# The layer norms' Newton rounds as two-tensor operations on GpSimd, and another number of head-stream steps between the front pieces of a two-layer decoder

### Which function is being tuned?

```python
def _layernorm(x, axis=-1, eps=1e-05):
    m = jnp.mean(x, axis=axis, keepdims=True)
    v = jnp.var(x, axis=axis, keepdims=True)
    return (x - m) / jnp.sqrt(v + eps)
...
    x = _layernorm(x + _L0_attn_ref(x, ...))                  # norm n=1: 16 heads of 8, causal, rotary
    x = _layernorm(x + _L0_xattn_ref(x, ctx_768, ctx_768, ...))  # n=2: one head over the context
    x = _layernorm(x + _L0_ffn_ref(x, ...))                   # n=3: 32 experts, 8 chosen by groups
    x = _layernorm(x + _L1_attn_ref(x, ...))                  # n=4: 16 heads, relative positions
    x = _layernorm(x + _L1_xattn_ref(x, ctx_768, mask, ...))  # n=5: 12 heads over the context, masked
    x = _layernorm(x + _L1_ffn_ref(x, ...))                   # n=6: a gate over 8 experts
```

### Which lines change?

On DVE a norm is now one piece: statistics, var + eps, the first guess, and a new operation that multiplies var + eps by -0.5; then it counts a new semaphore, nv. The three rounds and the last product are now 14 two-tensor operations on POOL (`rounds`), all on 128 x 2 values: y*y, times var, plus 1.5 (from a constant tile `fixed`), times y, three times; then mean*y and times -1. Each but the first waits for the one before on nw, which ACT waits for at 14. On POOL the norm's 6 pieces are: nothing, the wait for nv and round 1, round 2, round 3 with the last product, nothing, nothing. ACT applies the norm in the sixth piece as before. The low halves of the stream step that stands ahead of a piece come ahead of its round in POOL's order, the next step's behind it.

The tables SELF and WEIGHT are other numbers. The total of steps per front group stays. The core of the diff:

```diff
-STEPS = (110, 119, 316, 48, 39)
+STEPS = (74, 83, 208, 30, 21)
...
+        fixed = sb("fixed", [P, 2, QT])
...
-        WEIGHT = [SELF[0], [(1, 144), (1, 60), (4, 30), (1, 60), (1, 30), (7, 30), (1, 45), (1, 30), (0, 45)], [(1, 81), (1, 54), (5, 54), (1, 50), (4, 47), (8, 40), (8, 40), (1, 54), (0, 47)], SELF[1], None, [(1, 21), (1, 15), (2, 30), (0, 30)]]
+        WEIGHT = [SELF[0], [(1, 60), (1, 60), (4, 30), (1, 30), (1, 30), (7, 12), (1, 18), (1, 30), (0, 30)], [(1, 54), (1, 54), (5, 54), (1, 50), (4, 47), (8, 40), (8, 40), (1, 45), (0, 47)], SELF[1], None, [(1, 24), (1, 33), (2, 30), (0, 30)]]
...
-                act.wait_ge(nw[n].sem, nw[n].at(b, 1))
+                act.wait_ge(nw[n].sem, nw[n].at(b, 14))
...
+            def rounds(b, n, side):
+
+                done = 0
+
+                def then(m):
+                    m.then_inc(nw[n].sem, 1)
+                    nonlocal done
+                    done += 1
+                    if done < 14:
+                        pool.wait_ge(nw[n].sem, nw[n].at(b, done))
+
+                var, y, q = side.nr[:, 0, :], side.nri[:].bitcast(F32), side.nr[:, 1, :]
+                g = nc.gpsimd
+                yield
+                pool.wait_ge(nv[n].sem, nv[n].at(b, 1))
+                for last in (False, False, True):
+                    then(g.tensor_tensor(q, y, y, ALU.mult))
+                    then(g.tensor_tensor(q, q, var, ALU.mult))
+                    then(g.tensor_tensor(q, q, fixed[:, 0, :], ALU.add))
+                    then(g.tensor_tensor(y, y, q, ALU.mult))
+                    if last:
+                        then(g.tensor_tensor(q, side.mv[:, :, 0], y, ALU.mult))
+                        then(g.tensor_tensor(q, q, fixed[:, 1, :], ALU.mult))
+                    yield
+                yield
+                yield
...
-                yield
-                var, y, q = nr[:, 0, :], nri[:].bitcast(F32), nr[:, 1, :]
-                step(ts(var, mv[:, :, 1], EPS, None, ALU.add))
-                settle()
-
-                step(ts(nri[:], nr[:, 0, :].bitcast(I32), -0.5, float(0x5F3759DF), ALU.mult, ALU.add))
-                settle()
-                yield
-                for _ in range(3):
-                    step(stt(q, y, -0.5, y, ALU.mult, ALU.mult))
-                    settle()
-                    step(tt(q, q, var, ALU.mult))
-                    settle()
-                    step(stt(y, q, 1.5, y, ALU.add, ALU.mult))
-                    settle()
-                    yield
-                stt(q, mv[:, :, 0], -1.0, y, ALU.mult, ALU.mult).then_inc(nw[n].sem, 1)
-                yield
+                step(ts(side.nr[:, 0, :], side.mv[:, :, 1], EPS, None, ALU.add))
+                settle()
+                step(ts(side.nri[:], side.nr[:, 0, :].bitcast(I32), -0.5, float(0x5F3759DF), ALU.mult, ALU.add))
+                settle()
+                ts(side.nr[:, 0, :], side.nr[:, 0, :], -0.5, None, ALU.mult).then_inc(nv[n].sem, 1)
+                for _ in range(NORM):
+                    yield
```

More of the change, by code:

```diff
@@ L419, in decoder_kernel @@
         xs_ready = [count(f"xs_ready{n}") for n in range(7)]
-        nw = [count(f"nw{n}") for n in range(7)]
+        nv = [count(f"nv{n}") for n in range(7)]
+        nw = [count(f"nw{n}", 14) for n in range(7)]
         def both(name, per):
@@ L544, in decoder_kernel @@
         NORM = 6
[L546 to L547 removed]
+        SELF = [[(1, 40), (1, 10), (2, 44), (1, 25), (2, 25), (3, 20), (3, 34), (1, 18), (2, 16), (1, 8), (1, 20), (3, 51), (3, 30), (1, 50), (2, 45), (1, 65), (4, 40), (0, 36)], [(1, 40), (1, 34), (2, 40), (1, 25), (2, 25), (3, 20), (3, 20), (1, 20), (2, 13), (1, 60), (1, 20), (3, 30), (3, 30), (1, 56), (2, 50), (1, 50), (4, 40), (0, 40)]]
+        WEIGHT = [SELF[0], [(1, 60), (1, 60), (4, 30), (1, 30), (1, 30), (7, 12), (1, 18), (1, 30), (0, 30)], [(1, 54), (1, 54), (5, 54), (1, 50), (4, 47), (8, 40), (8, 40), (1, 45), (0, 47)], SELF[1], None, [(1, 24), (1, 33), (2, 30), (0, 30)]]
         CUT = 9
@@ L1406, in idle @@
             def idle(n):
-                for _ in range(PIECES[n]):
+                for _ in range(n):
                     yield
+            def rounds(b, n, side):
[21 more added lines that the diff above has]
+                yield
             def attention_low(b, i):
@@ L1420, in attention_low @@
                         yield
-                for _ in range(after):
+                for _ in range(1 + QUOTIENTS):
                     yield
+                yield from rounds(b, 3 * i + 1, front)
             def split_low(k):
@@ L1460, in context_attention @@
                     yield
-                for _ in range(2 + NORM):
-                    yield
+                yield
+                yield
+                yield from rounds(b, 2, front)
             def cross_steps(b, h_from, h_to):
+                norm = None if b.known(0) else rounds(b.plus(-1), 5, cross)
                 for n in range(h_from * NPAIR, h_to * NPAIR):
@@ L1470, in cross_steps @@
                     sub(xp_l[0:k_, n % 3, 0:w], xp_slot(1, n)[0:k_, 0:w], xp_high(n, k_, 0, w)).then_inc(xa_l[1].sem, 1)
+                    if not b.known(0) and 5 <= n < 5 + NORM:
+                        next(norm)
                     yield
-            run(pool, lambda n, b: [lambda: attention_low(b, 0), lambda: context_attention(b), lambda: idle(2), lambda: attention_low(b, 1),
-                                 lambda: cross_steps(b, 0, CUT), lambda: idle(5), lambda: cross_steps(b, CUT, XH), lambda: idle(7),
-                                 lambda: idle(8), lambda: idle(9)][n]())
+            run(pool, lambda n, b: [lambda: attention_low(b, 0), lambda: context_attention(b), lambda: chain(idle(PIECES[2] - NORM), rounds(b, 3, front)), lambda: attention_low(b, 1),
+                                 lambda: cross_steps(b, 0, CUT), lambda: chain(idle(PIECES[5] - NORM), rounds(b, 6, front)), lambda: cross_steps(b, CUT, XH), lambda: idle(PIECES[7]),
+                                 lambda: idle(PIECES[8]), lambda: chain(idle(PIECES[9] - NORM), rounds(b, 5, cross))][n]())
         @block.vector
@@ L1493, in _ @@
             v.memset(trib[:], 0.0).then_inc(dve_self, 1)
+            v.memset(fixed[:, 0, :], 1.5)
+            v.memset(fixed[:, 1, :], -1.0)
             dve.wait_ge(dve_self, 9)
@@ L1582, in normalise @@
             def normalise(b, n, side, res):
-                st6, mv, nr, nri, xs = side.st6, side.mv, side.nr, side.nri, source[n]
                 for t in range(QT):
-                    m = v.bn_stats(st6[:, t, :], res[:, t, :])
+                    m = v.bn_stats(side.st6[:, t, :], res[:, t, :])
                 step(m)
```

3 lines of the change are left out of this document (1 added, 2 removed).

### What did one profiled run look like?

One profiled execution on the slowest core, in us unless ns is written; L12 is line 12 of the kernel. 1 busy time (PEld: TensorE's weight loads), 2 busy tenths in 40 slices (PEclk: granted clock), 3 DMA queues, 4 the chain that ended last, 5 costly groups with the idle time before them and its releaser, 6 DMA issues.

```text
span 2259.7 us, 41500 instructions
## 1 busy us (share of the span) xinstructions
PE 1937.0 (86%) x14968; PEld 1486.2 (66%) x14968; DVE 1385.3 (61%) x3712; ACT 869.3 (38%) x1779; POOL 977.8 (43%) x992
## 2 busy tenths in 40 slices
PE   6676889998798988889898888989889898989997
PEld 3444567667676667666676676766667666767885
DVE  5455557646776557755676557764677655774553
ACT  2422334334433344334343343433443334433443
POOL 2302353445335553345435363344533555335554
PEclk9677799989999989999999999999999999999998
DMA  5000000000000000000000000000000000000000
GB/s 165 25 0 1 3 23 1 1 1 25 3 1 1 1 26 3 1 2 3 25 2 1 1 26 3 1 1 3 25 3 1 1 1 1 3 1 1 1 1 6
DMA packets 24110, 22.69 MB, mean 10 GB/s; under 512 B 16266, under 2 KB 22132, under 8 KB 23412
## 3 DMA queue, kind: packets, MB, share of 16 engines
q1 hardware_dynamic: 23892, 19.89, 3.2%
HBM read 18.83 MB, written 1.05 MB: 9 GB/s over the span
## 4 chain that ended last, share of the span: by engine, by line
PE 39%; issue 25%; DVE 17%; POOL 15%; ACT 3%; POOLq 0%; DVEq 0%; ACTq 0%
POOL xp_l L1404 10%; POOL pr_l L1404 5%; PE ps L939 3%; PE ps L924 3%; PE ps L940 3%; PE ps L1088 3%; PE ps L941 3%; PE ps L926 3%; PE ps L925 3%; PE ps L895 2%; DVE xmax_x L1759 2%; DVE smax L1677 2%; PE ps L890 1%; PE ps L1073 1%; PE ps L1075 1%
## 5 line engine op out<-in xcount | busy, mean ns | idle before, releaser
L1404 POOL TENSOR_TENSOR xp_l<-xp 128x512 f16<-128x512 f32 (+1 forms) x672 | 668.2, 996 | 1029.0 <-ACT xp L1266 1028.4
L1266 ACT ACTIVATE xp<-ps 128x512 f32<-128x512 f32 (+1 forms) x672 | 377.2, 563 | 626.1 <-PE ps L926 625.6
L1759 DVE TENSOR_REDUCE xmax_x<-ps 128x1 f32<-128x512 f32 x576 | 394.8, 688 | 294.8 <-PE ps L895 277.9
L1404 POOL TENSOR_TENSOR pr_l<-pr 128x512 f16<-128x512 f32 (+1 forms) x248 | 250.4, 1030 | 216.8 <-ACT pr L1221 197.6
L939 PE MATMUL ps<-xp,c_tok 128*97 128x256 bf16 (+1 forms) x624 | 179.6, 288 | 8.2 <-ACT xo_x L1276 7.3
L939 PE MATMUL ps<-xp,cx_tok 128*97 128x256 bf16 (+1 forms) x624 | 177.2, 284 | 8.6 <-ACT xo_x L1276 7.6
L940 PE MATMUL ps<-xp,c_tok 128*97 128x256 bf16 (+1 forms) x624 | 177.9, 285 | 0.0
L924 PE MATMUL ps<-xq_h,c_hl 99*128 99x256 f16 (+1 forms) x624 | 175.9, 282 | 1.3 <-ACT xp L1266 1.3
L926 PE MATMUL ps<-xq_h,c_hl 96*128 96x256 f16 (+1 forms) x624 | 175.9, 282 | 0.0
L940 PE MATMUL ps<-xp,cx_tok 128*97 128x256 bf16 (+1 forms) x624 | 175.6, 281 | 0.0
L924 PE MATMUL ps<-xq_h,cx_hl 99*128 99x256 f16 (+1 forms) x624 | 174.7, 280 | 1.0 <-ACT xp L1266 0.9
(11 more groups left out here) (354 smaller groups left out, 4327.9 us busy)
## 6 DMA issues: line engine op xcount, KB each, us to landing
ct<-in_ctxT SPq DMA_DIRECT2D x8, 600.4 KB
raw_tok<-in_ctx SPq DMA_DIRECT2D x8, 576.0 KB
c_wg<-in_wg SPq DMA_DIRECT2D x1, 1088.0 KB, 7.7
c_wu<-in_wu SPq DMA_DIRECT2D x1, 1088.0 KB, 9.9
c_wd<-in_wd SPq DMA_DIRECT2D x1, 1088.0 KB, 5.1
xin<-in_x SPq DMA_DIRECT2D x8, 128.0 KB, 2.1
out<-ys SPq DMA_DIRECT2D x8, 128.0 KB, 1.9
c_wd<-in_sel SPq DMA_DIRECT2D x1, 768.0 KB
```

The source lines that it names most:

```text
L1266: fn(xp_slot(i, n)[0:k_, 0:w], bank(first_bank + n % 2, k_, 0, w), ACT.Exp, scale=scale).then_inc(xa_e[i].sem, 1)
L1404: sub = lambda out, a, b_: nc.gpsimd.tensor_tensor(out, a, b_, ALU.subtract)
L1759: red(cross.xmax[:, t, c:c + 1], bank(PART_BANK[q], P, 0, PARTS[c][1]), AX.X, ALU.max).then_inc(xa_xd[1].sem, 1)
```

### How long did it take before?

| | |
|---|---|
| median of 3 runs | 2252.92 us (2249.48 to 2264.66) |
| the profiled execution | 2261.73 us, of it 2259.7 us from first to last instruction |
| mean granted clock of TensorE | 0.931 of full speed |
| busy PE / DVE / POOL / ACT | 86% / 61% / 43% / 38% |
| one element in the steady part, 994.04 to 1262.38 us | 268.34 us |
| of it self attention 0 / context attention / last feed-forward / experts / self attention 1 | 69.45 / 37.05 / 16.72 / 78.30 / 66.82 us |

### What was expected?

PE was taken as the bound, busy for 86% of the span. Terms of -6.4 us per element, -38 us over six, and +11 us for lone norms gave 2226 us against the median, range 2205 to 2243 (8 in 10: 2175 to 2285).

### Faster or slower?

Change in run time: -1.4%.

The changed kernel took 2222.81 us (median, 2215.86 to 2225.58), the kernel before 2252.68 us beside it. The ratio is 0.9862, with a 95% interval of 0.9832 to 0.9891. The forecast was 2226 us, and the median came out within 4 us of it. Part of that is luck: errors of both signs stand in the terms, and the profiled executions, which the sum was made from, lie 38 us apart where 27 were forecast.

A forecast was written before the change was run, and what follows sets the result against it.

The forecast's parts named there:

- (a): Last feed-forward's gate: PE's 4.05 us wait shrinks through earlier statistics and a step put before the gate; -3.5 us per element.
- (b): DVE's relief: PE waits less for the stream's reductions, 1.81 us of it in norm 4; -2.7 us per element.
- (e): New waits for POOL's low halves and at norms 3, 5 and 6; together +2.7 us per element.
- (c): Order tables at context attention, experts' routing (-0.9 each) and self attention 0 (+0.5); together -1.3 us per element.
- (d): PE's clock, 0.73 in norm 4 after idle stretches: half of the 3.3 us lost returns, -1.6 us per element.
- The wait of 4.05 us falls by 1.9 and 1.56, so -3.5 us: At the gate: 1.9 from the reduction and norm 5's round gone ahead of the statistics, 1.56 from an added step.
- rival of no change: Waits only move, since a step put before one wait is missing before another; 2256 us, between 2243 and 2275; chance 0.23.
- self attention 0 has one step fewer just ahead of its scores ... +0.5: In self attention 0's order table: the step taken from before the scores was priced as a loss of 0.5 us per element.
- 1.56 - 0.86 = +0.7 us: Norm 3: transposes ready at about 1194.7 instead of 1195.56, but one 1.56 us step fewer before them; +0.7 us.
- (f): First element's four norms and two at the end have nearly nothing beside them; each 1.9 us longer, +11 us in all.
- the slower rival: POOL's dependent operations too slow: 33 us per 0.1 us, gain gone at 0.34 us, 2286 us at 0.44; chance 0.22.
- The larger gain by the clock: Without idle stretches half the 10.7 us clock loss per element returns, with POOL's lower bound 0.10 us; 2178 us; chance 0.17.

The follow-up runs named there:

- tables_only: The kernel before with the changed kernel's order tables, all rounds still on DVE; 2268.74 us, ratio 1.0047 to the kernel before.
- rounds_only: The changed kernel, rounds on POOL, with the order tables of the kernel before; 2248.26 us, ratio 0.9968 to the kernel before.
- self0_old: The changed kernel with only self attention 0's order table as before; 2245.20 us, ratio 0.9937 to the kernel before.
- one_round: The changed kernel with one Newton round per norm instead of three, eight operations left out; 2148.06 us, ratio 0.9515 to the kernel before.
- double_ops: The changed kernel with a spare multiplication of the same size behind each of POOL's 14 operations; 2328.28 us, ratio 1.0314 to the kernel before.

### Why the prediction came out as it did

The five steady elements can be split by what PE waited for. They are 39.4 us shorter, 7.9 us an element, where -6.4 was forecast (PE's waits in them, before and after, us):

| wait | before | after | an element | forecast |
|---|---|---|---|---|
| gate and experts' first matmuls (a) | 20.2 | 8.0 | -2.4 | -3.5 |
| DVE's reductions, 890 and 895 (b) | 35.8 | 15.4 | -4.1 | -2.7 |
| POOL's low halves (e) | 1.4 | 9.9 | +1.7 | +2.7 with the next |
| transposes for xsf (e) | 7.4 | 6.7 | -0.1 | |
| other idle time (c) | 103.0 | 94.8 | -1.6 | -1.3 |
| PE's busy time (d) | 1172.8 | 1166.4 | -1.3 | -1.6 |

The last two rows are what is left over, and setting them beside (c) and (d) is a reading, not a proof.

**(a) The gate, -3.5.** Right on the wait (4.05 us an element to nothing), wrong on its worth. tables_only closes the same wait and is 0.5% slower than before; in after 10.0 - 0.5 us of it stand again at the experts' start, and the last feed-forward and the context attention together are only 1.4 us an element shorter. The failed step is "The wait of 4.05 us falls by 1.9 and 1.56, so -3.5 us": it followed the wait to its end, but not what became late next, which the prediction's own rival of no change asks.

**(b) DVE's relief, -2.7.** Right in kind, too small: -4.1 us an element. In the element read closely the waits went from 7.5 to 3.1 us. That (b) alone is next to no gain shows in rounds_only: the same relief, and 0.3% of time, since POOL's low halves take 25.1 us there.

**(c) The tables elsewhere, -1.3.** The step "self attention 0 has one step fewer just ahead of its scores ... +0.5" failed in sign. This sublayer gave -4.3 us an element, more than half of the whole gain, and self0_old, which puts only its table back, loses 17 us. The prediction priced the step that left the scores, and not the one that left norm 1. There PE hardly waited for the norm in either kernel, as the prediction says (0.15 us and none); what it waited for was DVE's work for the stream behind the norm's rounds, and that wait is what would have taken the step's 1.4 us back. How the rest of this sublayer's gain divides is open: its idle time fell by 1.8 us an element and PE's busy time by 2.5, at a clock of 0.95 and then 0.98.

**(d) The clock, -1.6.** Not settled. Norm 4 has 1.00 instead of 0.73, as was to be seen, but slow stretches stand elsewhere now: 0.93 and 0.92 in the experts and self attention 1. The mean clock of the two profiled executions fell from 0.931 to 0.926, but the fall lies in the beginning (0.84 to 0.82 over the first 460 us), where PE is idle for much of the time; in the five steady elements it is 0.95 and then 0.96. Over all executions the mean is the same, 0.927 for 54 of before (0.921 to 0.935) and for 4 of after (0.925 to 0.929). A stretch's clock given back isn't the run's.

**(e) New waits, +2.7.** Right in kind, too large. The low halves cost 1.7 us an element. The step "1.56 - 0.86 = +0.7 us" for norm 3 did not show as a wait: PE stood 1.3 us for xsf at its transposes, 1.38 before. PE's waits for xsf are 8.0 us more over the run, but they lie with the norms of the first elements, which (f) counts.

**(f) Six lone norms, +11.** Nearly: a lone norm is 2.06 us longer (7.06 for 5.00) where 1.9 was taken, and the beginning and the end are 4.1 + 4.7 = 8.8 us longer.

The sum against the spans: -37.6 us measured, -27 forecast; of it the six elements are -46 instead of -38. Against the medians it is -30 us, and the forecast looks better than its terms: (a) and (e) were each taken too large by about 1 us an element, which nearly cancels, (b) was too small by 1.4, and the profiled execution of before lay 9 us above its median while that of after lay 1 us above. That so much of this came out even is luck; which engine is relieved, which is loaded and where the new waits stand was foreseen.

**The rivals.** POOL's distance is 0.27 us, not 0.34 or more, so the slower rival did not come true. Its price was too low, though. 0.15 us more per operation cost some 100 us, about 70 us per 0.1 us against its 33: at its own bound of 0.44 us the kernel would by that slope (an estimate) have lost far more than the 33 us it names. The Trainium skill's page "GPSIMD Engine Reference" (When to use GPSIMD) puts GpSimd at about twice VectorE's time for two inputs. For the operation itself that is not so on two elements, 0.19 us against DVE's 0.16; from one dependent operation to the next it is 0.27 against 0.20. The waits did move, as the rival of no change says, but the two relieved engines made room for it: the sum of the three kinds fell from 103 to 73 us. The larger gain by the clock did not come.

### What carries over to other kernels?

Where two streams of work share the engines, a step put beside a wait or taken from it pays only if no other engine is late in that stretch. Moving a chain to another engine changes which engine that is: here the tables alone cost 0.5%, the move alone gave 0.3%, and both together 1.4%. So a change of engine and its order table are to be measured as a pair. Ask of a small chain not only how long it takes but what stands behind it in its engine's queue: the three-round kernel with the shortest chain, all of it on DVE in one piece, was 2.1% slower than the kernel before. A dependent chain of small operations has its best place where neither engine's queue is held long: of the splits tried here that was one round on DVE and two on POOL, 2.4% under the kernel before, while one more round on DVE gave all of it back. And over these kernels a microsecond of such waits went with about two of time, not with one, half of it in PE's busy time.

### What did the runs show of the hardware that was not expected?

- A dependent 128 x 2 operation on POOL takes 0.19 us and 0.27 us from start to start with its semaphore; an independent one may follow 0.15 us behind its neighbour (1018.27 to 1018.42).
- The operation that the change added to DVE has one input, and it too is held by POOL: L1633 above began at 1241.92 and ended at 1242.61, where POOL's low half ended at 1242.59. In the front norms it takes twice the time of the two operations of the same size ahead of it (DVE's groups of after: busy us, mean ns, idle before):

```profile
L1633 DVE TENSOR_SCALAR nr_f<-nr_f 128x2 f32<-128x2 f32 x40 | 14.0, 351 | 2.1 <-DVE nri_f L1631 0.8
...
L1629 DVE TENSOR_SCALAR nr_f<-mv_f 128x2 f32<-128x2 f32 x40 | 7.1, 178 | 1.4
...
L1631 DVE TENSOR_SCALAR nri_f<-nr_f 128x2 int32<-128x2 int32 x40 | 6.8, 170 | 1.4
```

  The prediction spoke of two inputs only. The Trainium skill's page "SBUF — State Buffer" (Who interferes with whom) also names tensor_scalar among the operations that can take the pair of ports shared with GpSimd. The trace agrees in that the two end together, 1242.61 and 1242.59 us; which ports were used it does not show.
- The mean clock follows the kernel: 0.947 to 0.955 over the executions of one_round, 0.903 to 0.905 over those of double_ops, and the same 14968 matmuls are busy for 1880.0 us in the one and 1967.4 us in the other.
